# Requesting the first window and the resident node table of a graph layer piece by piece

**Profiler page.** One profiled execution on the slowest core, in us unless ns is written; L12 is line 12 of the kernel. 1 busy time (PEld: TensorE's weight loads), 2 busy tenths in 40 slices (PEclk: granted clock), 3 DMA queues, 4 the chain that ended last, 5 costly groups with the idle time before them and its releaser, 6 DMA issues.

```text
span 4644.9 us, 86825 instructions
## 1 busy us (share of the span) xinstructions
PE 4156.8 (89%) x29913; PEld 2793.4 (60%) x29913; DVE 2278.7 (49%) x4771; ACT 1105.7 (24%) x2235; POOL 2936.2 (63%) x2905
## 2 busy tenths in 40 slices
PE   3356899989999999998799999999978999999998
PEld 1232455555666666666566667666655666666666
DVE  3459999877776566557522222232331222222223
ACT  4240223323444444444301111111110000000001
POOL 5205777888765555530277777777757777777776
PEclk8559999999999999999899999999989999999999
DMA  6344334443554455444688878787859887878785
GB/s 169 96 132 120 102 117 142 143 135 126 178 170 169 175 178 188 166 178 135 204 265 243 247 236 246 232 244 230 245 180 286 241 243 231 244 229 242 227 243 168
DMA packets 389592, 899.75 MB, mean 194 GB/s; under 512 B 93705, under 2 KB 242826, under 8 KB 381334
## 3 DMA queue, kind: packets, MB, share of 16 engines
q1 hardware_dynamic: 193272, 555.11, 35.2%
q0 software_dynamic: 133968, 275.85, 22.1%
q10 hardware_dynamic: 62000, 64.02, 4.9%
HBM read 660.96 MB, written 233.75 MB: 193 GB/s over the span
## 4 chain that ended last, share of the span: by engine, by line
PE 71%; DVE 13%; issue 5%; POOL 3%; ACT 2%; DMA 2%; SPq 2%; DVEq 1%; ACTq 1%; POOLq 0%
PE pair L927 33%; PE ps_misc L883 15%; PE sums L871 8%; PE pair L903 8%; DVE oh_s L1601 6%; DVE ol_s L1601 2%; PE pair L946 2%; PE pair L947 2%; SPq L657 1%; POOL rows_s L762 1%; PE pair L950 1%; PE pair L951 1%; POOL aggT L747 1%; DMA rows_s<-table,idx 1%; DMA win_s<-counts 1%
## 5 line engine op out<-in xcount | busy, mean ns | idle before, releaser
L762 POOL DMA_INDIRECT rows_s<-table,idx x2700 | 2840.2, 1052 | 1479.0 <-issue 805.6
L927 PE MATMUL pair<-parts_s,win_s 128*128 128x384 bf16 x9800 | 1695.0, 330 | 28.0 <-DMA win_s<-counts 28.0
L927 PEld LDWEIGHTS pair<-parts_s,win_s 128*128 128x128 bf16 x9800 | 960.6, 99 | 639.0 <-DMA win_s<-counts 30.9
L903 PE MATMUL pair<-oh_s,ol_s 128*128 128x392 bf16 (+1 forms) x4286 | 715.4, 301 | 129.1 <-DVE oh_s L1601 113.6
L1601 DVE TENSOR_TENSOR oh_s<-iota_w,keys 128x1568 bf16<-128x1568 f16 (+2 forms) x751 | 819.8, 1092 | 0.0
L1548 DVE TENSOR_TENSOR aggT<-aggT,sums 128x128 f32 x540 | 154.7, 286 | 1072.6 <-PE sums L871 1027.3
L871 PE MATMUL sums<-onehot_s,rows_s 128*128 128x128 bf16 x8100 | 551.4, 222 | 106.5 <-DMA rows_s<-table,idx 70.3
L871 PEld LDWEIGHTS sums<-onehot_s,rows_s 128*128 128x128 bf16 x8100 | 504.7, 99 | 176.1 <-issue 93.5
L903 PEld LDWEIGHTS pair<-oh_s,ol_s 128*128 128x128 bf16 x4286 | 377.4, 98 | 370.1 <-DVE oh_s L1601 139.5
L1601 DVE TENSOR_TENSOR ol_s<-iota_w,keys 128x512 bf16<-128x512 f16 (+3 forms) x751 | 404.1, 538 | 314.1 <-PE pair L903 309.6
L883 PE MATMUL ps_misc<-parts_s,win_s 128*128 128x384 bf16 x2450 | 452.0, 328 | 0.0
(11 more groups left out here) (175 smaller groups left out, 2114.1 us busy)
## 6 DMA issues: line engine op xcount, KB each, us to landing
win_s<-counts SPq DMA_DIRECT2D x700, 448.0 KB, 5.6
counts<-win_s SPq DMA_DIRECT2D x25, 3136.0 KB
counts<-aggT SPq DMA_DIRECT2D x25, 3136.0 KB
rows_s<-table,idx POOLq DMA_INDIRECT x2700
parts_s<-table SPq DMA_DIRECT2D x21, 1344.0 KB, 14.2
oh_s<-state ACTq DMA_DIRECT2D x150, 125.0 KB, 2.6
table<-raw ACTq DMA_DIRECT2D x100, 187.5 KB
state<-oh_s ACTq DMA_DIRECT2D x100, 125.0 KB, 3.4
```

The lines of the kernel that those rows point to most:

```text
L762: pool.indirect_dma_start(rows[:, k, j, :], None, table, bass.IndirectOffsetOnAxis(ap=idx[:, k, j:j + 1], axis=0)).then_inc(s_got[k], 16)
L903: t = nc.tensor.matmul(pair[m % 2][:, j * 512 + at:j * 512 + at + n], ol_s[:, buf, q, :], oh_s[:, buf, q * n:(q + 1) * n], start=first, st ...
L927: t = nc.tensor.matmul(bank[:, 0:PARTS * P], window[:, b, :], parts[:, b, :], start=(b == 0), stop=(b == BLOCKS - 1))
```

**Timings so far.**

| what | us |
| --- | --- |
| median of 3 runs | 4648.55 |
| lowest and highest run | 4645.23, 4649.48 |
| profiled execution, its time | 4646.62 |
| profiled execution, span of the trace | 4644.9 |
| TensorE busy | 4156.8 (89%) |
| GpSimd busy | 2936.2 (63%) |
| VectorE busy | 2278.7 (49%) |
| ScalarE busy | 1105.7 (24%) |

**Reference program.**

```python
h = linear(relu(layernorm(x)))
for i in range(3):
    m = h @ weight[i]
    agg = segment_sum(m[src], dst, 12500)   # the product with weight[i] is folded into the gates' weights
    h = gru_cell(agg, h, w_ih, w_hh, b_ih, b_hh)
return x + h
```

**Patch.** Before, SyncE waited for the stores of all 50 units and then requested, piece by piece, a part and the piece of window 0 that goes with it. After, it requests the seven pieces of window 0 first, each when the last layer's products have used that piece of the buffer. Then it requests the parts in the order in which the units that cover their rows are stored, each when those units are stored and the old piece is used. In the first layer the units are stored in the order of their rows; in the second the order is that of the mixed-in units (`unit`, which the diff calls, gives the unit's number from loop and place). The gathers wait as before.

```diff
--- before.py
+++ after.py
@@ -645,14 +645,31 @@
                     if ws >= 2:
                         store_dense(w - 2)
 
-                def load_window(layer, j, with_parts=False):
+                def units_stored(layers, needed):
+
+                    for k in range(2):
+                        sp.wait_ge(s_urS[k], 16 * ((UNITS // 2) * (layers - 1) + (needed + 1 - k) // 2))
+
+                def next_parts(layer):
+
+                    if layer == 1:
+                        order = list(range(UNITS))
+                    else:
+                        order = [unit(d, i)[0] for d in range(LOOPS + 1) for i in
+                                 (EARLY if d == 0 else TAIL if d == LOOPS else range(BODY))]
+                    needs = []
+                    for h in range(PIECES):
+                        a, z = blocks_of(h)
+                        of = range(a * P // UN, min(-(-z * P // UN), UNITS))
+                        needs.append((max(order.index(u) for u in of) + 1, h))
+                    return [(h, needed) for needed, h in sorted(needs)]
+
+                def load_window(layer, j):
 
                     w = j + (layer - 1) * DWINS
                     for h in range(PIECES):
                         a, z = blocks_of(h)
                         n = slice(a * P, z * P)
-                        if with_parts:
-                            load_parts(h, layer)
                         wait_past(sp, s_used[h], w)
                         sp.dma_start(win_s[:, n], counts[bass.ds(j, 1), :, n].rearrange("w p n -> p (w n)")).then_inc(
                             s_aL[h], 16)
@@ -661,10 +678,9 @@
                     if stage == 1:
                         for k in range(SLOTS):
                             sp.wait_ge(s_rS[k], 16 * CITER)
-                    else:
-                        for k in range(2):
-                            sp.wait_ge(s_urS[k], 16 * (UNITS // 2) * (stage - 1))
                     with sp.If(wide):
+                        if stage > 1:
+                            units_stored(stage - 1, UNITS)
                         sp.sem_inc(s_passed, 1)
                     with sp.Else():
                         if stage == 1:
@@ -682,7 +698,12 @@
                                 sp.wait_ge(s_aS[o], 16 * (DWINS // 2))
                             sp.dma_start(aggT[:, 0:ND], dense_dram).then_inc(s_aggL, 16)
                         else:
-                            load_window(stage - 1, 0, with_parts=True)
+                            layer = stage - 1
+                            load_window(layer, 0)
+                            for h, needed in next_parts(layer):
+                                wait_past(sp, s_used[h], (layer - 1) * DWINS)
+                                units_stored(layer, needed)
+                                load_parts(h, layer)
                             with sp.Fori(1, DWINS) as j:
                                 load_window(stage - 1, j)
 
```

**Forecast.** Between layers TensorE was taken to wait for DMA, along the requests for parts and window 0 after the last store. The sum was 4648.5 - 46 + 9 = 4611 us, between 4593 and 4635.

**After the run.** About level: a run takes 0.22% more time than it did.

The changed kernel takes 4654.96 us in the median of 16 runs (4651.19 to 4665.27), the kernel before 4645.68 us (16 runs, 4641.91 to 4653.73): a ratio of 1.0022, with an interval of 1.0015 to 1.003. It is a little slower, 9.3 us.

What follows compares the result with a forecast made beforehand.

Steps and rivals of the forecast that it cites:

- 46 us of gain: Both later layers: TensorE starts earlier, less what the gather's pace takes back; 23 us for each layer, 46 in all.
- The delay of the units by the loads: First gap: parts share the DMA engines with the unit stores, whose 3.37 us stand in the updates' chain; 5 us.
- The lead at the start: Each layer's start: fourth group multiplied about 30 us after the last store instead of 59; up to 29 us earlier.
- The loss of the lead to the gather: First 32 steps: TensorE runs at the gather's 6.25 us instead of about 6.1; 0.15 us a step, 5 us.
- The tail of the second layer: Second gap: five parts move under the tail and share the DMA engines with the unit stores; cost 4 us.
- The strongest way to no gain: Earlier start only waited out behind the evenly matched gather, delayed unit stores cost the rest; about 4650 us; same 0.08, slower 0.04.

**Why the prediction was wrong.**

The prediction was 4611 us, 37 us faster; the kernel became 9.3 us slower. The main cause of the outcome is that the parts were moved into a stage that had no room for them: six part loads of 1,344 KB among the 50 unit updates lengthen that stage from 156.9 to 178.0 us, 3.5 us for each load, and what the early start gains back in the two later layers is less, 3.1 and 10.6 us, because the gather sets the pace there. With only these six loads put back behind the units, the kernel took 4634.5 us, 0.23% faster than before, and the stage 156.6 us.

The prediction summed 46 us of gain, 23 us for each of the two layers, against 5 us for the units and 4 us for the end of the second layer. On the traces (7.3 us slower) the gain was 18.4 us, 8.1 us at the 176th product of the second layer and 10.3 us at that of the third; the units cost 21.1 us and the end of the second layer 5.0 us. A product is TensorE's multiplication of one gathered group of 5 x 128 rows, and lead is how much earlier it begins after its layer's first gather request than before the change. So of the miss of 44 us some 28 us lie in the gain and 16 us in the units.

**The delay of the units by the loads, put at 5 us, was 21.1 us.** This is the step that turned the sign: at 5 us the change would by this sum have been 7 to 9 us faster. The prediction saw that the unit store (3.4 us) stands in the chain of waits, and then took a small price for it. But before the change ScalarE already waited for such a store at 21 of the units, 17.7 us in all: the buffer of a unit is used again two units later, so a store that takes some us longer holds up a later unit. The time between two units, about 3.2 us as a rule, became 5.12, 4.56 and 3.78 us around the first load, 5.31 and 4.45 us around the second, and so on six times. At the first and the fifth load the chain of waits also runs through the store of a unit's state (6.07 and 6.88 us), which the fetch of a later unit waits for. The DMA engines fill up beside each load. In 4 us, from 3.4 us behind the first load's request on, their share was, before and after (window, us, busy times of the engines, clock, DMA share, GB/s):

```profile
2148.00:2152.00 4.00, 3.49 (x18) 2.84 (x18) 3.52 (x10) 2.31 (x6) 0.00 (x0) 1.00 0.53 152
```

```profile
2148.00:2152.00 4.00, 2.66 (x14) 2.06 (x12) 1.97 (x6) 1.17 (x3) 0.00 (x0) 1.00 1.00 334
```

The engines go from half busy to full, and a store that took about 3.4 us takes 5.6 to 7.1 us. Reading the parts of that gap from a table that nobody writes changed nothing (177.5 us for the stage, 4654.3 us in all), so it is the traffic beside the stores and not a clash on the table; whether the DMA engines or the memory behind them is the limit was not separated. The Trainium skill, "DMA: Bandwidth & Descriptors", section "Issuing engines are not separate DMA queues", says that DMAs started by different engines "will ultimately run on the same 16 DMA engines and interleave with each other". The trace agrees: beside SyncE's loads the stores that ScalarE requests took 5.6 to 7.1 us in the chain, and 3.4 to 3.7 us in that of the kernel before.

**The lead at the start, put at up to 29 us, was about 21 us.** That part of the mechanism was right: the wait for window pieces (13.7 us) is gone, and TensorE's fourth product comes 28.1 and 28.3 us after the first gather request instead of 49.8 and 49.2 us. The size was off because the prediction took the fifth product of before (at 2338.5 us) for the fourth, and so put it 59 us behind the last store instead of 51.7 us (start us, us, what):

```profile
2331.28 1.30 PE L871 MATMUL sums<-onehot_s,rows_s 128*128 128x128 bf16 x15
```

(By its own terms, 29 us less 5 us, the gain would also have been 24 us a layer and not 23.)

**The loss of the lead to the gather, put at 5 us, was 14 us in the second layer and 11 us in the third.** From the fourth to the 36th product TensorE took 193.1 us before (6.03 us a step) and 206.3 us after (6.45 us). Before, TensorE was late and had groups in stock, so it ran at its own pace (5.98 us a step in the changed kernel with the gather cut to three of five requests); after, it used up each group as it came. The prediction set an estimated 6.1 us of TensorE against the gather's 6.25 us. After the change the gather's requests for those groups came at 6.33 us a group (the last one of the fourth group at 24.3 us, of the 36th at 226.8 us), and TensorE's own pace was faster than estimated: these two differ by 0.3 us a step, and not by 0.15. On top of that the product fell from 3.8 to 7.6 us behind the last request of its group. With the gather cut to three of five requests in both kernels, the lead at the 84th product was 23.9 and 23.2 us instead of 7.7 and 10.1 us, and the change came out 17.9 us faster: it was the gather that took the lead away. The 7.7 and 10.1 us that stayed are about what the gather itself came forward (7.7 and 8.8 us at the 84th group), since TensorE no longer held it up at the start.

**The tail of the second layer (its last groups and units), put at 4 us, was 5.0 us.** From the 176th product to the first gather request of the next layer it took 39.0 us before and 44.0 us after; the new window 0 and five parts are now loaded beside the last gathers and units. In the tail before and after (columns as above):

```profile
3440.00:3460.00 20.00, 13.60 (x59) 10.98 (x59) 9.70 (x24) 6.95 (x17) 0.00 (x0) 0.76 0.15 46
```

```profile
3440.00:3460.00 20.00, 9.83 (x90) 8.54 (x88) 8.24 (x22) 2.88 (x7) 8.69 (x9) 0.77 1.03 326
```

The DMA share rises from 0.15 to 1.03. The two kernels are also some 20 us apart in where they stand then, so the 5.0 us are read from the products and not from these windows. In the kernel with the six loads put back behind the units and in the one that reads the other table, both with the second gap as changed, the same stretch took 43.8 and 43.5 us, so the cost does not rest on one trace. That the loads cause these 5 us was argued from the trace and not tested.

**The strongest way to no gain was named, and came true in the main.** The prediction said that TensorE and the gather might be so evenly matched that the earlier start is only waited out behind the gather, with the delayed stores on top, at about 4650 us. Both halves are what the runs show, though 7.7 and 10.1 us of the lead stayed, and the time is 5 us from it. It got too small a chance, because the two prices that decide it, the gather's pace against TensorE's and the slack of a unit's store, were estimated when rows for both could be read: ScalarE's 17.7 us of waits for the stores, and TensorE's 193.1 us for 32 steps.

In sum, measured on the traces, the two layers gained 13.7 us after the tail's 5.0 us were paid, and the units cost 20.9 us up to the next gather request. What the five early parts of the second gap are worth by themselves was not tried.

**What to carry to other kernels.**

Before a load is moved out of a gap, look at the stage that it moves into: if a small store there ends a wait at every other step, each large load beside it can lengthen that chain, though the DMA engines have room on average (here 3.5 us for each load, at a share of 0.46 over the units before the change). And an earlier start of one engine is worth only what the next supplier can follow: compare the two paces step by step, since a late engine that has a stock runs faster than one that takes each delivery as it arrives. Of the runs that do the whole computation, the fastest was the one that loaded the small window early and left the large parts of the first gap where they were, at 4634.5 us.

**What the runs showed of the hardware that was not expected.**

A gap of 11 us at TensorE's start vanished altogether. With the parts of the first gap requested after the units again, TensorE's fourth product came 39.2 us after the first gather request instead of 28.1 us, and by the 36th it was level (232.2 against 234.4 us): the gather had gone on meanwhile, and its last request for the 36th group came at 225.3 and 226.8 us. And the pace of the gather's requests did not fall where the DMA engines were full: in the kernel before, with parts and windows loading beside it, GpSimd issued 40 requests in 50 us at a DMA share of 1.07 (window, us, POOL busy with requests, clock, DMA share, GB/s), the same pace as the 80 in 100 us at a share of 0.82.

```profile
2281.00:2331.00 50.00, 37.61 (x40) 0.64 1.07 336
```

Only the landing of the rows varied, from 3.1 to 6.9 us in the second layer's chain of the changed kernel.
